# Moving a weight's low half and a unit's rotated sum to a later slot, and four gate buffers in the tail, in a linear-attention and feed-forward kernel

## The chip, the cores and the metric

The kernel runs on one core of one Trainium2 chip. The metric is the device time of one execution in microseconds (us), as the median of several runs. A core has five engines with an instruction stream each: TensorE (PE in the profile; its weight loads are PEld), VectorE (DVE), ScalarE (ACT), GpSimd (POOL) and SyncE (SP, which here only issues transfers). They wait for one another by semaphores alone, and each runs its own instructions in the order written.

## The reference

x is one sequence of 1024 rows of 256 numbers. All is float32.

```python
q = rope(x @ Wq.T)            # 16 heads of 128
k = rope(x @ Wk.T)            # 4 heads of 128, each shared by 4 heads of q
v = x @ Wv.T                  # 4 heads of 128
qf, kf = elu(q) + 1, elu(k) + 1
# causal, step by step: state += kf v^T; z += kf
o = (qf @ state) / (qf @ z + 1e-6)
x = layernorm(x + o @ Wo.T)
w1, w3, w2 = ternary(w1), ternary(w3), ternary(w2)     # hidden width 682
x = layernorm(x + (silu(x @ w1.T) * (x @ w3.T)) @ w2.T)
```

## The kernel before

**Split products.** TensorE multiplies in a reduced form of float32. To keep precision most operands are split in two: ScalarE copies a tile to its high half (rounded), and VectorE or GpSimd subtracts that from the tile, which gives the low half. A product is then three matmuls (high by low, high by high, low by high), or two where one side is ternary.

**Attention.** The sequence is worked in 4 pairs of 2 chunks of 128 rows. Each pair has 5 *units*: unit 5p is the keys of all 4 groups, and units 5p+1 to 5p+4 are the queries of one group each, 128 partitions by 4 heads by 256 rows. A unit u goes through these steps: `project` (TensorE, into PSUM `ps`), `swap_halves` (ScalarE, into `by_sin[u % 2]`), `times_sin` (GpSimd, L1540), `times_cos` (VectorE, L1069, into `by_cos[u % 2]`), `rotated` (VectorE, L1076: the sum of both), `exps` (ScalarE, L844), and `feature` (VectorE, L1087, which gives `qf` or, for keys, `kft`).

The work is an order written out by hand for each engine, in 32 *slots* (n = 8 pair + j; one slot is one group in one chunk). In slot n TensorE does `scores(n)` (L515 in the first pair), `items(n)` (pieces of the next pair's projections, L451), `out_project(n - 2)` (L599), in slots 6 and 7 of a pair `turn_k` (L502), then `turn_attn(n - 1)` (L572) and `attend(n)` (L551, L553, L557). VectorE begins a slot with `split_attn(n - 2)` (L1162, `at_lo`, which `out_project(n - 2)` needs), `normalise(n - 1)` (L1146 to L1156) and `mask(n)` (L1140, which `attend(n)` needs), and then does what is listed for slot j. The names of weights in the order code: `V` is Wv, `6` to `9` are the four pieces of Wo, and `split_weight(i)` on VectorE is the low half of piece i (L1059).

`project(8, 0)`, in slot 7 of the first pair, writes the PSUM banks that unit 7's product is read from by the cosine step, so it waits for `times_cos(7)`: `pe.wait_ge(v_cos, u)`. `turn_k(2)`, in slot 6, waits for `feature(5)`. GpSimd has little to do in these slots: `times_sin(6)` after unit 6's halves are swapped, then `times_sin(7)` after unit 7's.

**Feed-forward.** 4 blocks of 256 rows by 6 tiles of the hidden width (128, the last 42): tile i is `hidden(i)` (TensorE, L641, L634), silu on ScalarE (L914), `make_gate(i)` (VectorE, L1272, into `gate[i % 2]`), `split_gate(i)` (ScalarE, L794 `w_hi<-by_cos`), `gate_low(i)` (GpSimd, L1573), `down(i)` (TensorE, L667). `make_gate(i)` waits until the low half of tile i - 2 has been made, since both use one buffer. The last two tiles (22 and 23) are added by `last_down(s)` for each half s of the block's rows (L676 and L680), and VectorE then does `last_residual(s)` (L1326) and `last_variance(s)`, GpSimd a power, VectorE `last_normalise(s)`, and the output is stored. Before these, `row_stats2(2)` (L1304) and `row_variance2(2)` of the block ahead stand on VectorE.

Of the kernel before, what the change touches and what calls it, by code (L numbers as in the profile page):

```python
# [49 lines left out]
def build(nc, x_seq, x_t, wk_t, w_in, wo_t, w1_t, w3_t, w13_t, w2_t, w2_rest, masks, tables, out):  # L50
    with ExitStack() as ctx:
# [3 lines left out]
        def sem(name):  # L55
            return ctx.enter_context(nc.semaphore(name))
# [81 lines left out]
        g_lo = [g_at[:, HC + i, :] for i in range(HC)]  # L138
        tanh_h = [by_sin[0][:, 0, :], by_sin[0][:, 1, :]]
        gate_a = [by_sin[0][:, 2, :], by_sin[0][:, 3, :]]  # L140
        gate = [by_cos[0][:, 0, :], by_cos[0][:, 1, :]]
        r2 = [by_cos[i][:, 2:4, :] for i in range(2)]

        ps = ctx.enter_context(nc.psum_tensor("ps", [P, 8, 512], F32))
# [7 lines left out]
        def y2_ps(b, s):  # L152
            if b == PAIRS - 1:
                return ps[:, 7 if s else 3, 0:DM]
            return ps[:, 2, s * DM:(s + 1) * DM]
# [22 lines left out]
        LAST = PAIRS * HC - 1  # L178

        BY_SILU = 4  # L180

        def h_ps(i):
            return ps[:, H_BANK[i], :].rearrange("p (w t) -> p w t", w=2)
# [79 lines left out]
        f_ml = sem("last_rows_mean_ready")  # L263
        f_vl = sem("last_rows_variance_ready")
        v_o = sem("out_ready_by_dve")
        v_gl = sem("rest_gate_low_split")

        g_w = sem("weight_low_split_by_pool")
        g_sin = sem("unit_times_sin")
# [53 lines left out]
        def wait_gate_low(eng, i):  # L323

            b, j = divmod(i, HC)
            if j == HC - 1:
                eng.wait_ge(v_gl, b + 1)
            else:
                eng.wait_ge(f_gl, i + 1 - b)
# [86 lines left out]
        def _(pe):  # L416
# [252 lines left out]
                                                stop=False, skip_group_check=True)  # L669
                last.then_inc(f_d, 1)  # L670

            def last_down(s):

                y2, rows = y2_ps(PAIRS - 1, s), slice(s * P, (s + 1) * P)
                pe.wait_ge(f_g, LAST + 1)
                nc.tensor.matmul(y2, gate[LAST % 2][0:REST, rows], T2[0:REST, HC - 1, :].bitcast(F32),  # L676
                                 start=False, stop=False, skip_group_check=True)
                wait_gate_low(pe, LAST - 1)
                for m, gp in enumerate((g_hi, g_lo)):
                    last = nc.tensor.matmul(y2, gp[HC - 2][:, rows], T2[:, HC - 2, :], start=False, stop=m == 1,  # L680
                                            skip_group_check=True)
                last.then_inc(f_dl, 1)

            def items(n):
                pair, j = divmod(n, 8)
# [98 lines left out]
                hidden(i)  # L784
                down(i - 3)
            down(21)
            last_down(0)
            last_down(1)


        @block.scalar
        def _(act):
            def copy(out_ap, in_ap):
                return nc.scalar.activation(out_ap, in_ap, ACT.Copy)  # L794
# [125 lines left out]
            def split_gate(i):  # L920
                n = HID[i % HC]
                act.wait_ge(f_g, i + 1)
                if i >= HC:
                    act.wait_ge(f_d, i - HC + 1)
                copy(g_hi[i % HC][0:n, :], gate[i % 2][0:n, :]).then_inc(f_gh, 1)

            def normalise(b, s):
                act.wait_ge(f_nb, b + 1)
# [108 lines left out]
            tanh(18)  # L1037
            split_gate(16)
            split_gate(17)
            for i in range(19, 24):  # L1040
                tanh(i)
                split_gate(i - 1)
            normalise(2, 0)
            normalise(2, 1)
            act.wait_ge(v_o, 2)
# [4 lines left out]
        def _(dve):  # L1050
# [5 lines left out]
            def split_weight(i):  # L1056
                hi, lo = split_piece(i)
                dve.wait_ge(a_w, HIGH.index(i) + 1)
                nc.vector.tensor_tensor(lo, raw_piece(i), hi.bitcast(F32), ALU.subtract).then_inc(v_w, 1)  # L1059
# [199 lines left out]
            def make_gate(i):  # L1259
                n = HID[i % HC]  # L1260
                if i >= BY_SILU:
                    dve.wait_ge(f_th, i + 1)
                    silu, by = tanh_h, scale[0:n, 1:2]
                else:
                    dve.wait_ge(f_a, i + 1)
                    silu, by = gate_a, scale[0:n, 7:8]
                if i >= 2:
                    wait_gate_low(dve, i - 2)
                else:
                    dve.wait_ge(v_qf, unit(PAIRS - 1, 3) + 1)  # L1270
                h3 = h_ps(i)[UP:UP + n, 0, :] if i % HC == HC - 1 else h_ps(i)[:, 1, :]
                nc.vector.scalar_tensor_tensor(gate[i % 2][0:n, :], silu[i % 2][0:n, :], by,  # L1272
                                               h3, ALU.mult, ALU.mult).then_inc(f_g, 1)

            def rest_gate_low(i):
                dve.wait_ge(f_gh, i + 1)
                j = HC - 1
                nc.vector.tensor_tensor(g_hi[j][UP:UP + REST, :], gate[i % 2][0:REST, :],
                                        g_hi[j][0:REST, :].bitcast(F32), ALU.subtract).then_inc(v_gl, 1)

            def gates(*which):
                for i in which:
                    if i < BY_SILU:
                        silu_part(i)
                for i in which:
                    make_gate(i)
# [12 lines left out]
            def row_stats2(b):  # L1299
                dve.wait_ge(f_r, b + 1)  # L1300
                if b:
                    dve.wait_ge(f_nb, b)
                for s in range(2):
                    nc.vector.bn_stats(stats_b[:, s, :], r2[b % 2][:, s, :]).then_inc(f_bs, 1)  # L1304

            def row_variance2(b):
                for s in range(2):
                    dve.wait_ge(f_bs, 2 * b + s + 1)
                    nc.vector.bn_aggr(mv_b[:, s, :], stats_b[:, s, :]).then_inc(f_mv, 1)
                dve.wait_ge(f_mv, 2 * b + 2)  # L1310
                nc.vector.tensor_scalar(veps_b[:, :], mv_b[:, :, 1], LN_EPS, None, ALU.add).then_inc(f_ve, 1)
# [31 lines left out]
            def slot(n):  # L1343
# [38 lines left out]
                if j == 3:  # L1382
                    if pair == 0:
                        feature(3)
                    if pair == 0 or not more:
                        rotated(unit(pair, 4))
                    if more:
                        times_cos(nxt)
                    if pair == 0:
                        split_weight(V)  # L1390
                    if pair:
                        make_x1(pair - 1)
                    if pair == 1:
                        make_scales()
                if j == 4:
                    feature(unit(pair, 4))
                    if more and pair:
                        rotated(nxt)
                    if more:
                        times_cos(nxt + 1)  # L1400
                    if pair == 0:
                        rotated(nxt)
                if j == 5:
                    if more:
                        feature(nxt)
                        rotated(nxt + 1)
                    if 0 < pair < PAIRS - 1:
                        split_x1(pair - 1, misc_ps)
                if j == 6:
                    if pair == 0:  # L1410
                        feature(6)
                        split_weight(6)
                        times_cos(7)
                    elif more:
                        feature(nxt + 1)
                        if pair == 2:
                            ternary(0, raw1)
                        times_cos(nxt + 2)
# [82 lines left out]
            gates(20)  # L1501
            residual2(2)
            gates(21)
            gates(22)
            gates(23)
            row_stats2(2)
            row_variance2(2)
            last_residual(0)
            last_variance(0)
            last_residual(1)  # L1510
            shifts(2)
            last_variance(1)
            last_normalise(0)
            last_normalise(1)
# [3 lines left out]
        def _(pool):  # L1518
# [49 lines left out]
            def gate_low(i):  # L1568
                n = HID[i % HC]
                if n == REST:  # L1570
                    return
                pool.wait_ge(f_gh, i + 1)
                nc.gpsimd.tensor_tensor(g_lo[i % HC][0:n, :], gate[i % 2][0:n, :], g_hi[i % HC][0:n, :].bitcast(F32),  # L1573
                                        ALU.subtract).then_inc(f_gl, 1)

            def slot(n):
# [46 lines left out]
            gate_low(12)  # L1623
            power2(1)
            power(PAIRS - 1)
            for i in range(13, LAST):
                gate_low(i)
            power2(2)
            power_last(0)
# [46 lines left out]
```

## Time and profile before

| | |
|---|---|
| median of 3 runs | 267.93 us (267.88 to 268.22) |
| the profiled execution | 268.31 us |
| its span, first to last instruction | 266.5 us |
| TensorE busy | 258.9 us, 97% |
| VectorE busy | 210.4 us, 79% |
| ScalarE busy | 146.7 us, 55% |
| GpSimd busy | 131.9 us, 50% |
| mean granted TensorE clock | 0.992 of full speed |

The busy times come from one profiled execution, which took 268.31 us in all: 1.8 us of it lie outside the span. A row of a timeline gives a start and a length in us; VectorE's and ScalarE's neighbours overlap in these records by some 0.1 us, and matmuls by more, so that starts are compared with starts. An idle time is in square brackets with what ended it.

### The profile page before, as it was taken

What the parts mean: (1) busy time and instruction counts of PE and PEld (TensorE: products, weight loads), DVE (VectorE), ACT (ScalarE), POOL (GpSimd) and SP (SyncE); (2) the same over time, 40 slices, a digit from 0 to 9 for tenths busy, and PEclk for the clock granted to TensorE, in tenths of its full rate; (3) what the DMA queues carried; (4) which work ended last, traced back from release to release, by engine and by line L of the source; (5) the groups of instructions that cost most, each with busy time, mean ns of one, the idle gap of its engine ahead of it and who ended that gap; (6) DMA issues with size and microseconds to landing.
All of it is one profiled execution on the core that took longest, in us unless ns stands there. A gap on an engine that the chain in (4) does not pass through costs nothing.

```text
span 266.5 us, 5237 instructions
## 1 busy us (share of the span) xinstructions
PE 258.9 (97%) x1996; PEld 244.4 (92%) x1996; DVE 210.4 (79%) x390; ACT 146.7 (55%) x216; POOL 131.9 (50%) x89
## 2 busy tenths in 40 slices
PE   8999999989999999999999999999999999999992
PEld 7968888979999999999999999999999999999881
DVE  2876969998865979978949699899978859557565
ACT  4695777547454846392833554736264474434751
POOL 0896676704583264448525455194655416213452
PEclk9999999999999999999999999999999999999996
DMA  7944000503900010000000000000000000100102
GB/s 263 405 141 157 0 2 1 160 0 102 333 17 2 0 42 1 2 0 2 0 0 2 1 2 0 5 0 0 2 0 2 0 2 0 41 2 0 43 0 79
DMA packets 5796, 12.10 MB, mean 45 GB/s; under 512 B 546, under 2 KB 2572, under 8 KB 5772
## 3 DMA queue, kind: packets, MB, share of 16 engines
q1 hardware_dynamic: 5340, 11.12, 12.0%
q10 hardware_dynamic: 432, 0.66, 0.7%
q8 instruction: 16, 0.26, 0.4%
q14 instruction: 8, 0.07, 0.1%
HBM read 10.73 MB, written 1.05 MB: 44 GB/s over the span
## 4 chain that ended last, share of the span: by engine, by line
PE 93%; DVE 2%; ACT 2%; issue 1%; POOL 1%; POOLq 0%; ACTq 0%; DVEq 0%
PE ps L451 19%; PE ps L599 16%; PE ps L551 10%; PE ps L553 9%; PE ps L641 6%; PE ps L532 6%; PE ps L572 5%; PE ps L427 3%; PE ps L667 3%; PE ps L481 3%; PE ps L557 2%; PE ps L515 2%; PE ps L463 2%; PE ps L502 1%; PE ps L581 1%
## 5 line engine op out<-in xcount | busy, mean ns | idle before, releaser
L1540 POOL TENSOR_TENSOR by_sin<-by_sin,cos_sin 128x1024 f32<-128x1024 f32 x18 | 43.9, 2439 | 48.9 <-ACT by_sin L794 48.9
L794 ACT ACTIVATE by_sin<-ps 64x1024 f32<-64x1024 f32 (+1 forms) x40 | 39.1, 978 | 30.5 <-PE ps L451 29.6
L1545 POOL TENSOR_TENSOR q_lo<-qf,q_hi 128x512 fp32r<-128x512 f32 x24 | 36.2, 1510 | 30.0 <-ACT q_hi L794 30.0
L553 PE MATMUL ps<-state,qf 128*128 128x129 f32 x224 | 43.3, 275 | 0.0
L451 PE MATMUL ps<-xc_lo,w_hi 128*128 128x256 f32 x144 | 42.9, 298 | 0.0
L451 PE MATMUL ps<-xc_hi,w_lo 128*128 128x256 f32 x144 | 40.6, 282 | 0.0
L451 PE MATMUL ps<-xc_hi,w_hi 128*128 128x256 f32 x144 | 40.6, 282 | 0.0
L1069 DVE TENSOR_TENSOR by_cos<-ps,cos_sin 128x1024 f32<-128x1024 f32 x18 | 22.0, 1222 | 17.9 <-ACT by_sin L794 17.7
L553 PEld LDWEIGHTS ps<-state,qf 128*128 128x128 f32 x224 | 34.0, 192 | 0.0
L599 PE MATMUL ps<-wo_hi,at_lo 128*128 128x256 f32 x116 | 32.9, 284 | 1.0 <-DVE at_lo L1162 1.0
L599 PE MATMUL ps<-wo_lo,at_hi 128*128 128x256 f32 x116 | 32.7, 282 | 0.0
L599 PE MATMUL ps<-wo_hi,at_hi 128*128 128x256 f32 x116 | 32.6, 281 | 0.0
L1573 POOL TENSOR_TENSOR w_hi<-by_cos,w_hi 128x256 fp32r<-128x256 f32 x20 | 14.7, 743 | 34.1 <-ACT w_hi L794 34.1
L451 PEld LDWEIGHTS ps<-xc_lo,w_hi 128*128 128x128 f32 x144 | 27.3, 189 | 3.1 <-issue 2.1
L451 PEld LDWEIGHTS ps<-xc_hi,w_hi 128*128 128x128 f32 x144 | 27.3, 190 | 1.9 <-issue 1.1
L1076 DVE SCALAR_TENSOR_TENSOR by_cos<-by_cos,by_sin 128x1024 f32<-128x1024 f32 x18 | 27.0, 1502 | 1.8 <-POOL by_sin L1540 1.8
L844 ACT ACTIVATE qf<-by_cos,neg_one 128x1024 f32<-128x1024 f32 x15 | 17.3, 1152 | 19.5 <-PE ps L557 13.7
L451 PEld LDWEIGHTS ps<-xc_hi,w_lo 128*128 128x128 f32 x144 | 27.3, 190 | 0.0
L1162 DVE TENSOR_TENSOR at_lo<-ps,at_hi 128x512 fp32r<-128x512 f32 x29 | 19.8, 684 | 7.2 <-ACT at_hi L794 7.2
L794 ACT ACTIVATE at_hi<-ps 128x512 fp32r<-128x512 f32 x29 | 17.2, 592 | 14.9 <-PE ps L572 14.7
L551 PE MATMUL ps<-raw,probs 128*128 128x129 f32 x128 | 24.8, 275 | 0.0
L599 PEld LDWEIGHTS ps<-wo_hi,at_lo 128*128 128x128 f32 x116 | 21.8, 188 | 1.3 <-DVE at_lo L1162 1.2
(159 smaller groups left out, 669.4 us busy)
## 6 DMA issues: line engine op xcount, KB each, us to landing
raw_ffn<-wo_t SPq DMA_DIRECT2D x4, 512.0 KB, 3.3
raw_ffn<-w_t SPq DMA_DIRECT2D x3, 640.0 KB, 4.6
raw_ffn<-w_in SPq DMA_DIRECT2D x3, 512.0 KB, 7.7
xt<-x_t SPq DMA_DIRECT2D x4, 256.0 KB, 6.5
raw<-w_in SPq DMA_DIRECT2D x2, 512.0 KB, 6.1
x_all<-x_seq SPq DMA_DIRECT2D x2, 512.0 KB, 6.4
out<-x_all SPq DMA_DIRECT2D x7, 128.0 KB, 1.7
cos_sin<-tables SPq DMA_DIRECT2D x3, 256.0 KB, 4.5
```

The costliest lines, as they stand in the source:

```text
L451: last = nc.tensor.matmul(dst[:, h, :], wp[:, k, h * P:(h + 1) * P], xp[:, k, :], start=(k == 0 and m == 0), stop=(k == KT - 1 and m == 2))
L532: last = nc.tensor.matmul(score_ps, kp, qp, start=(m == 0), stop=(m == 2))
L551: last = nc.tensor.matmul(o, probs[:, h * P:(h + 1) * P], values, start=True, stop=chunk == 0)
L553: last = nc.tensor.matmul(o, qf[(GROUPS * pair + g) % 2][:, h, c * P:(c + 1) * P], state[:, g, 0:VW], start=False, stop=True)
L599: last = nc.tensor.matmul(y_ps[:, c, :], ap[:, h * P:(h + 1) * P], wp[:, hh, :], start=(hh == 0 and m == 0 and c == 0), stop=(hh == HEADS ...
L794: return nc.scalar.activation(out_ap, in_ap, ACT.Copy)
L844: nc.scalar.activation(dst, by_cos[u % 2][:, :, :], ACT.Exp, bias=neg_one[:, :]).then_inc(a_ex, 1)
L1069: nc.vector.tensor_tensor(by_cos[u % 2][:, :, :], unit_ps(u), table(pair, 0), ALU.mult).then_inc(v_cos, 1)
L1076: nc.vector.scalar_tensor_tensor(by_cos[u % 2][:, :, :].rearrange(flat), by_cos[u % 2][:, :, :].rearrange(flat), 1.0, by_sin[u % 2][:, :, ...
L1162: nc.vector.tensor_tensor(lo, at_ps, hi.bitcast(F32), ALU.subtract).then_inc(v_al, 1)
L1540: nc.gpsimd.tensor_tensor(by_sin[u % 2][:, :, :], by_sin[u % 2][:, :, :], sin, ALU.mult).then_inc(g_sin, 1)
L1545: nc.gpsimd.tensor_tensor(q_lo[n % 2][:, :, :], qf[(GROUPS * pair + g) % 2][:, :, c * P:(c + 1) * P], q_hi[n % 2][:, :, :].bitcast(F32), A ...
```

## The change

In the first pair, VectorE's list changes in slots 3 to 6. The low half of Wv leaves slot 3 for the end of slot 5. The rotated sum of unit 5 (the keys of the second pair) leaves slot 4 for slot 5, and `feature(5)` leaves slot 5 for slot 6. In the tail, tiles from 4 on use four gate buffers in place of two; the low half of tile 22 goes from GpSimd to VectorE (`last_gate_low`); ScalarE splits gate i - 1 before the silu of tile i for i from 19 to 22; `row_stats2(2)` moves ahead of gate 22 and `shifts(2)` ahead of `last_residual(0)`; and `last_down` does tile 22's high products of both halves first.

```diff
-        gate = [by_cos[0][:, 0, :], by_cos[0][:, 1, :]]
+        gate_at = [by_cos[0][:, 0, :], by_cos[0][:, 1, :]] + gate_a
+        def gate(i):
+            return gate_at[i % 4 if i >= BY_SILU else i % 2]
...
-            def last_down(s):
+            def last_down(part, s):
                 y2, rows = y2_ps(PAIRS - 1, s), slice(s * P, (s + 1) * P)
+                if part == "high":
+                    pe.wait_ge(f_gh, LAST)
+                    nc.tensor.matmul(y2, g_hi[HC - 2][:, rows], T2[:, HC - 2, :], start=False, stop=False,
+                                     skip_group_check=True)
+                    return
                 pe.wait_ge(f_g, LAST + 1)
...
-            last_down(0)
-            last_down(1)
+            for part in ("high", "low"):
+                for s in range(2):
+                    last_down(part, s)
...
-            for i in range(19, 24):
+            for i in range(19, LAST):
+                split_gate(i - 1)
                 tanh(i)
-                split_gate(i - 1)
+            tanh(LAST)
+            split_gate(LAST - 1)
...
-                if i >= 2:
+                if i >= BY_SILU + 4:
+                    wait_gate_low(dve, i - 4)
...
+            def last_gate_low():
+                i = LAST - 1
+                dve.wait_ge(f_gh, i + 1)
+                nc.vector.tensor_tensor(g_lo[i % HC][:, :], gate(i), g_hi[i % HC][:, :].bitcast(F32),
+                                        ALU.subtract).then_inc(v_gl, 1)
...
                     if more:
                         times_cos(nxt)
-                    if pair == 0:
-                        split_weight(V)
...
+                if j == 5:
                     if pair == 0:
                         rotated(nxt)
-                if j == 5:
-                    if more:
+                        rotated(nxt + 1)
+                        split_weight(V)
+                    elif more:
                         feature(nxt)
                         rotated(nxt + 1)
...
                 if j == 6:
                     if pair == 0:
-                        feature(6)
+                        feature(nxt)
+                        feature(nxt + 1)
                         split_weight(6)
                         times_cos(7)
...
             gates(21)
+            row_stats2(2)
             gates(22)
             gates(23)
-            row_stats2(2)
             row_variance2(2)
+            last_gate_low()
+            shifts(2)
             last_residual(0)
             last_variance(0)
             last_residual(1)
-            shifts(2)
```

On VectorE, from the mask of slot 5 to the cosine step of slot 6, before (`kft` is the keys' feature, unit 5, and `qf0` that of unit 6; `wo_lo` is the low half of Wo's first piece):

```order
63 L1140 TENSOR_TENSOR probs<-ps,const 128x512
64 L1087 SCALAR_TENSOR_TENSOR kft<-kft,by_cos1 128x1024
65 L1076 SCALAR_TENSOR_TENSOR by_cos0<-by_cos0,by_sin0 128x1024
66 L1162 TENSOR_TENSOR at_lo<-ps,at_hi 128x512
67 L1146 TENSOR_SCALAR den<-ps 128x4
68 L1149 TENSOR_TENSOR state<-ps,state 128x129
69 L1151 RECIPROCAL rden<-den 128x4
70 L1156 TENSOR_TENSOR attn<-ps,rden 128x512
71 L1140 TENSOR_TENSOR probs<-ps,const 128x512
72 L1087 SCALAR_TENSOR_TENSOR qf0<-qf0,by_cos0 128x1024
73 L1059 TENSOR_TENSOR wo_lo<-raw_ffn,wo_hi 128x1024
74 L1069 TENSOR_TENSOR by_cos1<-ps,cos_sin1 128x1024
```

The same place of the changed kernel, whose lines are numbered 9 higher:

```order
61 L1149 TENSOR_TENSOR probs<-ps,const 128x512
62 L1085 SCALAR_TENSOR_TENSOR by_cos1<-by_cos1,by_sin1 128x1024
63 L1085 SCALAR_TENSOR_TENSOR by_cos0<-by_cos0,by_sin0 128x1024
64 L1068 TENSOR_TENSOR w_lo<-raw,w_hi 128x1024
65 L1171 TENSOR_TENSOR at_lo<-ps,at_hi 128x512
69 L1165 TENSOR_TENSOR attn<-ps,rden 128x512
70 L1149 TENSOR_TENSOR probs<-ps,const 128x512
71 L1096 SCALAR_TENSOR_TENSOR kft<-kft,by_cos1 128x1024
72 L1096 SCALAR_TENSOR_TENSOR qf0<-qf0,by_cos0 128x1024
73 L1068 TENSOR_TENSOR wo_lo<-raw_ffn,wo_hi 128x1024
74 L1078 TENSOR_TENSOR by_cos1<-ps,cos_sin1 128x1024
```

Slot 5 now ends with three passes of 1024 columns where it had two, and slot 6 has three (71 to 73) ahead of the cosine step where it had two (72 and 73).

On VectorE in the tail, before, from the gate of tile 21 on (the first row is the gates of tiles 21 and 22, the next that of tile 23):

```order
340 L1272 SCALAR_TENSOR_TENSOR by_cos0<-by_sin0,scale,ps 128x256 x2
341 L1272 SCALAR_TENSOR_TENSOR by_cos0<-by_sin0,scale,ps 42x256
342 L1304 BN_STATS stats_b<-by_cos0 128x6 x2
343 L1309 BN_AGGR mv_b<-stats_b 128x2 x2
344 L1311 TENSOR_SCALAR veps_b<-mv_b 128x2
345 L1326 SCALAR_TENSOR_TENSOR by_cos1<-ps,scale,x_all 128x256
```

And of the changed kernel:

```order
341 L1286 SCALAR_TENSOR_TENSOR by_cos0<-by_sin0,scale,ps 128x256
342 L1325 BN_STATS stats_b<-by_cos0 128x6 x2
343 L1286 SCALAR_TENSOR_TENSOR by_sin0<-by_sin0,scale,ps 128x256
344 L1286 SCALAR_TENSOR_TENSOR by_sin0<-by_sin0,scale,ps 42x256
345 L1330 BN_AGGR mv_b<-stats_b 128x2 x2
346 L1332 TENSOR_SCALAR veps_b<-mv_b 128x2
347 L1299 TENSOR_TENSOR w_hi<-by_sin0,w_hi 128x256
348 L1338 SCALAR_TENSOR_TENSOR shift<-mv_b,rstd_b 128x2
349 L1347 SCALAR_TENSOR_TENSOR by_cos1<-ps,scale,x_all 128x256
```

The statistics (342) now stand ahead of the gates of tiles 22 and 23, and a low half (347) and a shift (348) stand between the variance and the first residual (349).

## Rows read from the trace of the kernel before

**Rows 1.** The page's first part: busy us, share of span, instructions.

```profile
PE 258.9 (97%) x1996; PEld 244.4 (92%) x1996; DVE 210.4 (79%) x390; ACT 146.7 (55%) x216; POOL 131.9 (50%) x89
```

**Rows 2.** Timeline of TensorE, slots 5 to 7: start, us, line, out<-in.

```profile
51.31 1.02 PE L515 MATMUL ps<-qf,x_all 128*128 128x512 f32 x2
...
54.78 0.39 PE L599 MATMUL ps<-wo_hi,at_lo 128*128 128x256 f32 x1 [1.01 <-DVE at_lo L1162]
...
56.32 0.60 PE L572 MATMUL ps<-const,attn 128*128 128x128 f32 x4
...
58.77 1.02 PE L515 MATMUL ps<-qf,x_all 128*128 128x512 f32 x2
...
61.05 0.28 PE L599 MATMUL ps<-wo_hi,at_lo 128*128 128x256 f32 x1
...
62.48 0.60 PE L502 MATMUL ps<-const,kft 128*128 128x128 f32 x4
...
64.47 1.02 PE L515 MATMUL ps<-qf,x_all 128*128 128x512 f32 x2
```

**Rows 3.** Timeline of VectorE, from slot 3's end into slot 6.

```profile
44.75 2.26 DVE L1059 TENSOR_TENSOR w_lo<-raw,w_hi 128x1024 fp32r<-128x1024 f32 x1
...
51.75 2.37 DVE L1076 SCALAR_TENSOR_TENSOR by_cos<-by_cos,by_sin 128x1024 f32<-128x1024 f32 x1
54.05 0.68 DVE L1162 TENSOR_TENSOR at_lo<-ps,at_hi 128x512 fp32r<-128x512 f32 x1
...
56.31 1.22 DVE L1087 SCALAR_TENSOR_TENSOR kft<-kft,by_cos 128x1024 f32<-128x1024 f32 x1
...
60.86 1.22 DVE L1087 SCALAR_TENSOR_TENSOR qf<-qf,by_cos 128x1024 f32<-128x1024 f32 x1
61.99 1.22 DVE L1059 TENSOR_TENSOR wo_lo<-raw_ffn,wo_hi 128x1024 fp32r<-128x1024 f32 x1
```

**Rows 4.** Timeline of ScalarE and of GpSimd in slots 4 to 6.

```profile
51.56 0.58 ACT L794 ACTIVATE at_hi<-ps 128x512 fp32r<-128x512 f32 x1
...
61.25 1.03 ACT L794 ACTIVATE by_sin<-ps 64x1024 f32<-64x1024 f32 x1 [1.07 <-PE ps L451]
...
50.65 2.39 POOL L1540 TENSOR_TENSOR by_sin<-by_sin,cos_sin 128x1024 f32<-128x1024 f32 x1 [1.37 <-ACT by_sin L794]
63.39 2.38 POOL L1540 TENSOR_TENSOR by_sin<-by_sin,cos_sin 128x1024 f32<-128x1024 f32 x1 [10.34 <-ACT by_sin L794]
```

**Rows 5.** Timeline: three meetings of a GpSimd and a VectorE pass.

```profile
171.40 1.28 POOL L1545 TENSOR_TENSOR q_lo<-qf,q_hi 128x512 fp32r<-128x512 f32 x1 [7.26 <-ACT q_hi L794]
171.46 2.57 DVE L1236 SCALAR_TENSOR_TENSOR w_hi<-raw_ffn,scale,xt 128x1280 fp32r<-128x1280 f32 x1
...
178.60 2.25 POOL L1545 TENSOR_TENSOR q_lo<-qf,q_hi 128x512 fp32r<-128x512 f32 x1
179.64 2.55 DVE L1236 SCALAR_TENSOR_TENSOR w_hi<-raw_ffn,scale,raw 128x1280 fp32r<-128x1280 f32 x1
...
73.08 2.37 POOL L1545 TENSOR_TENSOR q_lo<-qf,q_hi 128x512 fp32r<-128x512 f32 x1 [2.73 <-ACT q_hi L794]
73.10 1.22 DVE L1087 SCALAR_TENSOR_TENSOR qf<-qf,by_cos 128x1024 f32<-128x1024 f32 x1
```

**Rows 6.** Timeline of ScalarE, VectorE and GpSimd in the tail.

```profile
257.98 0.47 ACT L914 ACTIVATE by_sin<-ps,scale 42x256 f32<-42x256 f32 x1 [0.16 <-PE ps L634]
...
258.74 0.48 DVE L1272 SCALAR_TENSOR_TENSOR by_cos<-by_sin,scale,ps 42x256 f32<-42x256 f32 x1 [0.71 <-POOL w_hi L1573]
259.14 0.74 DVE L1304 BATCH_NORM_STATS2 stats_b<-by_cos 128x6 f32<-128x256 f32 x2
...
260.38 0.69 POOL L1561 TENSOR_TENSOR rstd_b<-veps_b,neg_half 128x2 f32<-128x2 f32 x1 [0.81 <-DVE veps_b L1311]
...
260.52 0.48 DVE L1326 SCALAR_TENSOR_TENSOR by_cos<-ps,scale,x_all 128x256 f32<-128x256 f32 x1 [0.22 <-PE ps L680]
```

**Rows 7.** A window behind the last matmul: length, busy, then granted clock.

```profile
262.50:263.00 0.50, 0.00 (x0) 0.00 (x0) 0.43 (x3) 0.50 (x2) 0.00 (x0) 0.50 0.00 0
```

More of the change, by code:

```diff
@@ L265, in build @@
         v_o = sem("out_ready_by_dve")
-        v_gl = sem("rest_gate_low_split")
+        v_gl = sem("gate_low_split_by_dve")
         g_w = sem("weight_low_split_by_pool")
@@ L325, in wait_gate_low @@
             b, j = divmod(i, HC)
-            if j == HC - 1:
+            if j == HC - 1 or i == LAST - 1:
                 eng.wait_ge(v_gl, b + 1)
@@ L670, in down @@
                 last.then_inc(f_d, 1)
-            def last_down(s):
+            def last_down(part, s):
                 y2, rows = y2_ps(PAIRS - 1, s), slice(s * P, (s + 1) * P)
+                if part == "high":
[3 more added lines that the diff above has]
+                    return
                 pe.wait_ge(f_g, LAST + 1)
-                nc.tensor.matmul(y2, gate[LAST % 2][0:REST, rows], T2[0:REST, HC - 1, :].bitcast(F32),
+                nc.tensor.matmul(y2, gate(LAST)[0:REST, rows], T2[0:REST, HC - 1, :].bitcast(F32),
                                  start=False, stop=False, skip_group_check=True)
                 wait_gate_low(pe, LAST - 1)
[L679 to L682, printed above, removed]
+                nc.tensor.matmul(y2, g_lo[HC - 2][:, rows], T2[:, HC - 2, :], start=False, stop=True,
+                                 skip_group_check=True).then_inc(f_dl, 1)
             def items(n):
@@ L924, in split_gate @@
                     act.wait_ge(f_d, i - HC + 1)
-                copy(g_hi[i % HC][0:n, :], gate[i % 2][0:n, :]).then_inc(f_gh, 1)
+                copy(g_hi[i % HC][0:n, :], gate(i)[0:n, :]).then_inc(f_gh, 1)
             def normalise(b, s):
@@ L1266, in make_gate @@
                     silu, by = gate_a, scale[0:n, 7:8]
-                if i >= 2:
+                if i >= BY_SILU + 4:
+                    wait_gate_low(dve, i - 4)
+                elif i >= 2 and i % 4 < 2:
                     wait_gate_low(dve, i - 2)
-                else:
+                elif 2 <= i < BY_SILU:
+                    wait_gate_low(dve, i - 2)
+                elif i < 2:
                     dve.wait_ge(v_qf, unit(PAIRS - 1, 3) + 1)
                 h3 = h_ps(i)[UP:UP + n, 0, :] if i % HC == HC - 1 else h_ps(i)[:, 1, :]
-                nc.vector.scalar_tensor_tensor(gate[i % 2][0:n, :], silu[i % 2][0:n, :], by,
+                nc.vector.scalar_tensor_tensor(gate(i)[0:n, :], silu[i % 2][0:n, :], by,
                                                h3, ALU.mult, ALU.mult).then_inc(f_g, 1)
@@ L1277, in rest_gate_low @@
                 j = HC - 1
-                nc.vector.tensor_tensor(g_hi[j][UP:UP + REST, :], gate[i % 2][0:REST, :],
+                nc.vector.tensor_tensor(g_hi[j][UP:UP + REST, :], gate(i)[0:REST, :],
                                         g_hi[j][0:REST, :].bitcast(F32), ALU.subtract).then_inc(v_gl, 1)
+            def last_gate_low():
[3 more added lines that the diff above has]
+                                        ALU.subtract).then_inc(v_gl, 1)
             def gates(*which):
@@ L1572, in gate_low @@
                 pool.wait_ge(f_gh, i + 1)
-                nc.gpsimd.tensor_tensor(g_lo[i % HC][0:n, :], gate[i % 2][0:n, :], g_hi[i % HC][0:n, :].bitcast(F32),
+                nc.gpsimd.tensor_tensor(g_lo[i % HC][0:n, :], gate(i)[0:n, :], g_hi[i % HC][0:n, :].bitcast(F32),
                                         ALU.subtract).then_inc(f_gl, 1)
@@ L1625, in _ @@
             power(PAIRS - 1)
-            for i in range(13, LAST):
+            for i in range(13, LAST - 1):
                 gate_low(i)
```

## The prediction

> **What bounds the kernel now.** I read the page's busy shares first: TensorE has work for 258.9 us of a span of 266.5 [rows 1], so an edit shows in the time only where it takes away or adds a wait of TensorE, or shortens what follows its last matmul. Then TensorE's timeline. It has one long wait in the attention: at 54.78 `out_project(3)` begins after 1.01 us of idle, ended by `at_lo` on VectorE [rows 2]. The wait costs more than its idle time, since the matmuls behind it start up again. From the scores' start to the first product behind `out_project` slot 5 takes 56.32 - 51.31 = 5.01 us, and slot 6, with the same matmuls and no wait, 62.48 - 58.77 = 3.71 [rows 2]. So the stall costs 1.30 us.
>
> VectorE's timeline says why `at_lo` is late. It starts at 54.05, and ahead of it stands `rotated(5)`, 51.75 for 2.37 us [rows 3], where the same kind of pass over 1024 columns takes 1.22 elsewhere (56.31, 60.86, 61.99). In that time GpSimd has `times_sin(6)`, 50.65 to 53.04 [rows 4]; `rotated(5)` ends 1.08 us after that. A VectorE pass with two operands from SBUF and a GpSimd pass do not run at once here: one waits for the end of the other. Passes that read PSUM (`at_lo`, masks, cosine steps) are not held up.
>
> The rule of the Trainium skill for this is on the page "SBUF — State Buffer", section "Who interferes with whom": a VectorE instruction with two SBUF inputs and a GpSimd instruction that reads SBUF exclude each other, and the one that issues first has the shared ports to its end. What it would make of the change stands below.
>
> **The change, slots 3 to 5.** Without Wv's low half at 44.75 (2.26 us [rows 3]) slot 4 on VectorE is early, but its last step, the cosine step of unit 6, waits for ScalarE's swap as before, so nothing is won up to about 51.8. With `rotated(5)` gone, `split_attn(3)` comes next. Its high half on ScalarE is done at 51.56 + 0.58 = 52.14 [rows 4], so it starts at about 52.18, 1.87 earlier than 54.05. It ends at 52.9, before TensorE wants it at 54.78 - 1.30 = 53.5 (an estimate). The stall goes: -1.30.
>
> **Slot 5 to slot 6 on VectorE.** From `at_lo` to the first long pass of a slot are 56.31 - 54.05 = 2.26 us, and long passes follow one another at 61.99 - 60.86 = 1.13 [rows 3]. So `rotated(5)` starts at 52.18 + 2.26 = 54.44, `rotated(6)` at 55.57, Wv's low half at 56.70 (GpSimd is idle from 53.04 on, so each takes 1.22), and slot 6 begins at 57.83. With 2.26 again `feature(5)` is at 60.09, `feature(6)` at 61.22 to 62.44, and the low half of Wo's first piece would start at 62.35. Then `times_cos(7)` follows, for which `project(8, 0)` in slot 7 waits. Slot 6 has one long pass more ahead of it than before, so the work that was moved is no longer hidden there.
>
> **Who is next to the ports.** TensorE is 1.30 us earlier in slot 6. ScalarE's swap of unit 7 follows `project(7, 1)` with no other wait, so it goes from 61.25 to 59.95, and GpSimd's `times_sin(7)` from 63.39 to 62.09 [rows 4]. Before, it came after the low half of Wo (61.99 to 63.21 [rows 3]) and met nothing. Now it comes while `feature(6)` holds the ports, 0.26 us ahead of the low half. [rows 5] show three such meetings. At 178.60 GpSimd is ready behind one VectorE pass, and VectorE's next pass, back to back at 179.64, takes 2.55: GpSimd went first. At 171.40 GpSimd leads by 0.06 and VectorE waits (2.57). At 73.08 it leads by 0.02 and is the one to wait (2.37 for what takes 1.28). A lead of 0.26 is beyond these, so I take GpSimd first. It runs from the end of `feature(6)` for 2.38 us, to about 64.75. The low half of Wo ends 1.08 later at 65.83, as `rotated(5)` did; `times_cos(7)` starts 0.09 before that and ends at 66.96.
>
> TensorE: from the end of `at_lo` (54.73) to the end of the 12 matmuls that waited for it were 56.32 - 54.73 = 1.59 us [rows 2, 3]. So `out_project(5)` starts at 66.96 + 1.59 = 68.55. Before it started 61.05 - 58.77 = 2.28 after the scores' 64.47, at 66.75 [rows 2]. TensorE is then **1.80 us later** than before, the stall that went included. `turn_k(2)` is wanted at about 61.2 and gets `kft` at 61.35; what that costs (0.2 at most) lies inside the larger wait. Slot 7's other needs (`at_lo`, the mask) are ready two steps ahead of their matmuls, and behind it TensorE has no idle time that could take the delay up until the tail.
>
> By the skill's rule in "Who interferes with whom" the lead alone decides, GpSimd has it, and the term is the same 1.80. The 0.02 us of the third meeting show that a lead in the records is not quite one in the chip. The page "Perfetto Trace Analysis", section "GPSIMD Instruction", calls a GpSimd instruction's recorded span unreliable, which is a reason to leave VectorE a fair chance. No run here yet shows this meeting.
>
> Bounds for the term: below, VectorE first, -0.45 (worked out under the rivals); above, about 0.4 more, if the long passes leave later by the unshown waits between them.
>
> **The tail.** The last product chain hangs on VectorE's `last_residual(0)` at 260.52 [rows 6]; from there to the end VectorE runs without a pause that TensorE causes, and nothing behind it changes. Gate 23 starts at 258.74 after a wait for GpSimd; its silu is done at 257.98 + 0.47 = 258.45, so with four buffers it starts at 258.5. GpSimd's power began 260.38 - 258.74 = 1.64 after that gate, with the two statistics (0.74, 0.66 start to start) between. Without them it starts at 258.5 + 0.98 = 259.46 and ends 0.69 later at 260.15; the shift (0.15) now stands ahead of the residual, so the residual starts at 260.3. TensorE's side is ready before: VectorE's low half of tile 22 is done at about 259.8, and one matmul behind it at 260.2. Gain 0.2; between 0 (VectorE's low half and GpSimd's power in each other's way) and 0.3 (gate 23's whole wait). I take 0.15. The wait of `down(21)` goes too, but it was not what the residual hung on. The other gates have no buffer wait that TensorE feels.
>
> Four gate buffers, the order of silu and split, and the earlier statistics otherwise cost nothing: the silu of tile 21 is some 0.2 later behind a split, and TensorE's queue of `down` products covers that.
>
> **Sum.** 268.31 + 1.80 - 0.15 = 269.96 for the profiled execution, which lay 0.38 above the median of 267.93. So 269.6 us as a median, slower by 0.6%.
>
> **The rivals.**
> - *VectorE keeps the ports* (faster; decided where GpSimd's lead of 0.26 is gone: `times_sin(7)` 0.3 later, or VectorE 0.3 earlier). The low half of Wo is at 62.35, `times_cos(7)` at 63.48 to 64.71, and `out_project(5)` at 64.71 + 1.59 = 66.30, 0.45 before the old 66.75. With the tail: 267.93 - 0.45 - 0.15 = 267.3. For it speaks that the lead comes from six added durations; against it, that all six are measured and the meetings go GpSimd's way from 0.06 on.
> - *The clock falls in the gap.* TensorE would stand idle for about 2.8 us in slot 7. Behind the last matmul the granted clock is 0.50, that is 1.2 GHz [rows 7], so idleness does bring it down; whether 2.8 us do, no row shows. If so, matmuls after the gap run slower for a time. Slot 6 takes 64.47 - 58.77 = 5.7 us of matmuls; if such a stretch ran at half speed it would cost 5.7 more, if no part of it, 0. I take a third, 2 us: 271.6.
> - *The moved work is hidden anyway* (all or most of both terms cancel): the cosine step would have to end within 0.2 us of where TensorE wants it, at 64.1. That needs both the ports for VectorE and a shorter slot 5. Then 266.5 to 267. I see no row for it.
>
> **How the numbers follow.** Forecast 0.50, with a range of its own of 269.1 to 270.1; VectorE first 0.18; the clock falls 0.20; the third 0.02; the rest, 0.10, for sizes in between, half of it close to no change. A difference under 0.2% (0.5 us) can't be told from none here. Faster: 0.18 + 0.02 = 0.20; same 0.05; slower 0.75. The range runs from just below the VectorE-first case, 267.2, up to 271.8, which takes in the clock's case.
>
> **What would show it.** In the profile after, with TensorE 1.3 us early in slots 5 and 6: no wait of `out_project(3)` for `at_lo`; `times_sin(7)` starting near 62.1 and ending near 64.8; Wo's low half with a length of about 3.4 us; a wait of L451 for `by_cos` of 2.5 to 3 us near 67; the residual of the last rows 0.15 closer to the last `hidden`. A length of 1.22 for Wo's low half would prove the forecast wrong at the meeting; so would a `times_sin(7)` of 3.4. A granted clock under 1.00 behind 67 would be the second rival.

## The result, and the profile after

The changed kernel takes 270.83 us (269.98 to 271.72, 5 runs) against 268.06 of the kernel before (267.88 to 268.61, 5 runs): a ratio of 1.0107, 95% interval 1.009 to 1.0124, so 2.9 us slower by the ratio and 2.8 between the medians. The profiled execution took 270.67 us with a span of 268.9. In the changed kernel TensorE's lines are numbered 3 higher in these slots, VectorE's 9, ScalarE's 7 and GpSimd's 23.

TensorE's timeline of the changed kernel, slots 5 to 7 (start, us, line, out<-in, idle before it in square brackets), answers to [rows 2]:

```profile
50.57 1.02 PE L518 MATMUL ps<-qf,x_all 128*128 128x512 f32 x2
...
54.30 0.60 PE L575 MATMUL ps<-const,attn 128*128 128x128 f32 x4
...
56.74 1.02 PE L518 MATMUL ps<-qf,x_all 128*128 128x512 f32 x2
...
60.35 0.28 PE L602 MATMUL ps<-wo_lo,at_hi 128*128 128x256 f32 x1
60.66 0.66 PE L505 MATMUL ps<-const,kft 128*128 128x128 f32 x4
...
62.70 1.02 PE L518 MATMUL ps<-qf,x_all 128*128 128x512 f32 x2
66.32 0.52 PE L454 MATMUL ps<-xc_lo,w_hi 128*128 128x256 f32 x1 [2.60 <-DVE by_cos L1078]
66.65 0.42 PE L454 MATMUL ps<-xc_hi,w_hi 128*128 128x256 f32 x1
66.86 0.41 PE L454 MATMUL ps<-xc_hi,w_lo 128*128 128x256 f32 x1
...
69.82 0.28 PE L602 MATMUL ps<-wo_hi,at_hi 128*128 128x256 f32 x1
69.94 0.28 PE L602 MATMUL ps<-wo_lo,at_hi 128*128 128x256 f32 x1
...
70.77 0.60 PE L505 MATMUL ps<-const,kft 128*128 128x128 f32 x4
```

The wait of slot 5 is gone: from the scores to L575 are 54.30 - 50.57 = 3.73 us, where [rows 2] have 5.01. In its place stands one of 2.60 us in slot 7, for unit 7's cosine step. And behind it the matmuls start 0.21 us apart (66.65, 66.86), up to about 69.8, where they are 0.12 apart again (69.82, 69.94). All starts here are 0.74 earlier than in [rows 2], since slot 5 itself begins at 50.57 and not at 51.31; that comes from the first microseconds, below.

Three windows of the changed kernel (columns: window, its length, busy us and instructions of PE, PEld, DVE, ACT, POOL, then the granted clock, the share of the DMA engines, GB/s) answer to [rows 7]:

```profile
61.50:66.30 4.80, 2.23 (x15) 1.41 (x14) 4.80 (x4) 2.36 (x4) 4.80 (x2) 1.00 0.03 5
66.30:69.70 3.40, 3.38 (x16) 3.40 (x17) 3.25 (x7) 0.00 (x0) 2.21 (x2) 0.51 0.94 348
69.70:73.00 3.30, 3.30 (x31) 3.30 (x31) 0.45 (x1) 1.59 (x3) 0.00 (x0) 0.99 1.07 368
```

The granted clock is about half, 1.2 GHz, in the 3.4 us behind the gap, and 2.4 GHz before and after. It was still 1.00 while TensorE stood idle (the first window holds the gap) and fell as the projection began. The matmuls of 256 columns then start 0.21 us apart; the same matmuls at the full clock are 0.12 apart.

VectorE, GpSimd and ScalarE of the changed kernel in the same stretch answer to [rows 3, 4]:

```profile
51.42 0.69 DVE L1171 TENSOR_TENSOR at_lo<-ps,at_hi 128x512 fp32r<-128x512 f32 x1 [0.34 <-ACT at_hi L801]
...
53.71 2.35 DVE L1085 SCALAR_TENSOR_TENSOR by_cos<-by_cos,by_sin 128x1024 f32<-128x1024 f32 x2
55.97 1.22 DVE L1068 TENSOR_TENSOR w_lo<-raw,w_hi 128x1024 fp32r<-128x1024 f32 x1
...
60.52 1.22 DVE L1096 SCALAR_TENSOR_TENSOR qf<-qf,by_cos 128x1024 f32<-128x1024 f32 x1
61.65 3.39 DVE L1068 TENSOR_TENSOR wo_lo<-raw_ffn,wo_hi 128x1024 fp32r<-128x1024 f32 x1
64.96 1.21 DVE L1078 TENSOR_TENSOR by_cos<-ps,cos_sin 128x1024 f32<-128x1024 f32 x1
...
61.36 2.60 POOL L1563 TENSOR_TENSOR by_sin<-by_sin,cos_sin 128x1024 f32<-128x1024 f32 x1 [9.08 <-ACT by_sin L801]
```

Both rotated sums now take 2.35 us together (53.71, x2). The low half of Wo's first piece takes 3.39 in place of 1.22, because GpSimd's product with the sines, ready at 61.36 while `feature(6)` ran, came first. This is the meeting of the prediction.

The tail of the changed kernel answers to [rows 6]:

```profile
260.49 0.47 ACT L921 ACTIVATE by_sin<-ps,scale 42x256 f32<-42x256 f32 x1 [0.42 <-PE ps L637]
...
260.99 0.48 DVE L1286 SCALAR_TENSOR_TENSOR by_sin<-by_sin,scale,ps 42x256 f32<-42x256 f32 x1 [0.41 <-ACT by_sin L921]
...
262.74 0.16 DVE L1338 SCALAR_TENSOR_TENSOR shift<-mv_b,rstd_b 128x2 f32<-128x2 f32 x1 [0.58 <-POOL rstd_b L1584]
262.94 0.48 DVE L1347 SCALAR_TENSOR_TENSOR by_cos<-ps,scale,x_all 128x256 f32<-128x256 f32 x1
```

The last gate waits for its silu and no longer for GpSimd, and the residual starts 262.94 - 260.49 = 2.45 us behind the start of that silu, where it was 260.52 - 257.98 = 2.54 [rows 6]: 0.09 us nearer.

### The profile page after: what moved, and what is told of

Read it like the earlier page. It is cut to its first block, busy times and chain, and to the rows that moved or that the text cites. A ratio compares the mean times of both kernels' runs of the same rounds, so it can differ in the third digit from the quotient of the medians.

```text
span 268.9 us, 5235 instructions
## 1 busy us (share of the span) xinstructions
PE 259.8 (97%) x1996; PEld 245.2 (91%) x1996; DVE 211.8 (79%) x391; ACT 146.6 (55%) x216; POOL 130.4 (48%) x88
## 4 chain that ended last, share of the span: by engine, by line
PE 72%; DVE 3%; POOL 1%; issue 1%; ACT 0%; POOLq 0%; ACTq 0%
PE ps L602 15%; PE ps L454 13%; PE ps L554 8%; PE ps L556 8%; PE ps L644 7%; PE ps L535 6%; PE ps L575 4%; PE ps L670 3%; PE ps L484 3%; PE ps L560 2%; DVE wo_lo L1068 1%; PE ps L505 1%; PE ps L637 1%; PE ps L612 1%; DVE by_cos L1078 0%
## 5 line engine op out<-in xcount | busy, mean ns | idle before, releaser
L1568 POOL TENSOR_TENSOR q_lo<-qf,q_hi 128x512 fp32r<-128x512 f32 x24 | 35.1, 1463 | 34.5 <-ACT q_hi L801 34.4
L454 PE MATMUL ps<-xc_hi,w_lo 128*128 128x256 f32 x144 | 41.2, 286 | 0.0
L454 PE MATMUL ps<-xc_hi,w_hi 128*128 128x256 f32 x144 | 41.2, 286 | 0.0
L454 PEld LDWEIGHTS ps<-xc_hi,w_hi 128*128 128x128 f32 x144 | 27.9, 194 | 1.7 <-issue 0.9
L454 PEld LDWEIGHTS ps<-xc_hi,w_lo 128*128 128x128 f32 x144 | 27.9, 194 | 0.0
L1085 DVE SCALAR_TENSOR_TENSOR by_cos<-by_cos,by_sin 128x1024 f32<-128x1024 f32 x18 | 25.5, 1419 | 1.8 <-POOL by_sin L1563 1.8
L1165 DVE TENSOR_TENSOR attn<-ps,rden 128x512 f32<-128x512 f32 x32 | 22.1, 692 | 1.1
L554 PE MATMUL ps<-v,probs 128*128 128x129 f32 x128 | 22.8, 275 | 0.0
```

What stands on the lines that cost most here:

```text
L454: last = nc.tensor.matmul(dst[:, h, :], wp[:, k, h * P:(h + 1) * P], xp[:, k, :], start=(k == 0 and m == 0), stop=(k == KT - 1 and m == 2))
L554: last = nc.tensor.matmul(o, probs[:, h * P:(h + 1) * P], values, start=True, stop=chunk == 0)
L1085: nc.vector.scalar_tensor_tensor(by_cos[u % 2][:, :, :].rearrange(flat), by_cos[u % 2][:, :, :].rearrange(flat), 1.0, by_sin[u % 2][:, :, ...
L1165: nc.vector.tensor_tensor(attn[:, :].rearrange("p (b h d) -> p b h d", b=2, h=2), o_ps[:, :, :, 0:HD], rb, ALU.mult).then_inc(v_at, 1)
L1568: nc.gpsimd.tensor_tensor(q_lo[n % 2][:, :, :], qf[(GROUPS * pair + g) % 2][:, :, c * P:(c + 1) * P], q_hi[n % 2][:, :, :].bitcast(F32), A ...
```

## The experiments

Start-up differs from execution to execution, so a profile is read in two pieces that don't hold it: *slots 5 to 7*, from the scores' start in slot 5 (L515, L518) to the second set of key transposes (L502, L505), and *the rest*, from there to the end of the span. In the kernel before these are 68.19 - 51.31 = 16.88 and 266.5 - 68.19 = 198.31 us; in the changed kernel 70.77 - 50.57 = 20.20 and 268.9 - 70.77 = 198.13. A span is known to 0.1 us, and so is the rest. The ratio is that of several runs to the kernel before on the same chip; where the text gives it in us, it is the ratio's distance from 1 times the kernel before, which can differ by 0.2 us from the distance of the medians.

| kernel | slots 5 to 7 | the rest | ratio (95%) |
|---|---|---|---|
| before | 16.88 | 198.31 | |
| changed | 20.20 | 198.13 | 1.0107 (1.009 to 1.0124) |
| e1, slots only | 20.21 | 198.29 | 1.0101 (1.0075 to 1.0126) |
| e2, tail only | 16.88 | 198.13 | 0.9992 (0.998 to 1.0003) |
| e3, changed, gap filled | 18.68 | 198.14 | 1.0057 (1.0043 to 1.0072) |
| e4, changed, VectorE first | 16.52 | 198.24 | 0.9983 (0.9971 to 0.9996) |
| e5, sum moved, Wv not | 16.06 | 198.13 | 0.9966 (0.9956 to 0.9976) |
| e6, Wv moved only | 17.25 | 198.26 | 1.0035 (1.0021 to 1.0049) |
| e9, the same again | 17.26 | 198.23 | 1.0018 (1.0006 to 1.003) |
| e7, changed, Wo's half later | 16.69 | 198.18 | 0.999 (0.9977 to 1.0002) |
| e8, e5 with one step of ScalarE later | 15.78 | 198.16 | 0.9956 (0.994 to 0.9973) |

**e1 and e2: the two halves of the change apart.** e1 has the edits to VectorE's slots 3 to 6 and the old tail; e2 has the old slots and all the rest of the change.

> Only the moves in slots 3 to 6; the tail is that of before. Theory (the loss comes from the cosine step of unit 7, 1.8 us later because GpSimd has the shared ports, plus about 1.4 us of matmuls at the lower clock behind the gap): the time is that of the changed kernel plus the tail's 0.15, about 271.0 us, 2.9 over the kernel before. Rival (part of the loss comes from the tail's four buffers and new order): 1 us or more below the changed kernel, under 270.

> Only the tail and the gate buffers; slots 3 to 6 are those of before. Theory: 0.1 to 0.3 us faster than the kernel before, 267.9 to 267.7, the first residual of the last rows some 0.2 us closer to the last hidden product. Rival (the tail costs): slower by 0.5 us or more.

e1 took 271.1 us, the whole loss. Slots 5 to 7 are as long as in the changed kernel, with the same wait (2.59 us). e2 took 268.11 against 268.17: its ratio can't be told from no change, but the rest is 0.18 us shorter in its profile, and in all kernels with the new tail it is 198.13 to 198.24 where the old tail has 198.23 to 198.31. So the tail gives some 0.1 us, at most 0.2, and costs nothing; no ratio shows it by itself.

**e3: filling the gap.** Eleven more products in slot 7, ahead of the projection that waits; their result is not used.

```diff
                 elif j == 7 and more:
+                    if n == 7:
+                        pe.wait_ge(a_kn, 3)
+                        for _ in range(11):
+                            nc.tensor.matmul(misc_ps[:, 0:P], ones[:, :], ones[:, :], start=True, stop=True)
                     project(nxt + 3, 0)
```

> The changed kernel with 11 extra float32 products of 128 by 128 by 128 in slot 7 ahead of the first half of unit 8's projection, in a PSUM bank that is free there; their result is not used. Theory (the clock falls because TensorE idles in the gap, and costs about 1.45 us behind it): the extra products lie in the wait and cost nothing, the granted clock stays at 1.00 and the matmuls behind the gap start 0.12 us apart, so the time falls by 1.3 to 1.5 us to about 269.4. Rival (the matmuls behind the gap are slow for another reason, such as the loads by DMA that run beside them): they stay 0.21 us apart, and the time stays at 270.8 or rises.

It took 269.66 us; the ratio is 0.0050 lower than the changed kernel's, which is 1.3 us. In the record each of the 11 products is two matmuls (x22). TensorE of e3, the scores of slot 7 and what follows, and then a window of e3 behind the gap:

```profile
62.72 1.02 PE L518 MATMUL ps<-qf,x_all 128*128 128x512 f32 x2
63.58 2.62 PE L728 MATMUL ps<-ones 128*128 128x128 f32 x22
66.33 0.36 PE L454 MATMUL ps<-xc_lo,w_hi 128*128 128x256 f32 x1
66.53 0.28 PE L454 MATMUL ps<-xc_hi,w_hi 128*128 128x256 f32 x1
66.65 0.28 PE L454 MATMUL ps<-xc_hi,w_lo 128*128 128x256 f32 x1
```

```profile
66.30:69.70 3.40, 3.37 (x29) 3.40 (x29) 3.28 (x7) 0.00 (x0) 2.23 (x2) 1.00 0.95 353
```

The projection starts at the same time as in the changed kernel (66.33 for 66.32), so the products lay in the wait; but the clock stays at 1.00 and the matmuls start 0.12 apart. The DMA engines are as busy as in the changed kernel's window (0.95 for 0.94), so they are not what made it slow. Slots 5 to 7 are 20.20 - 18.68 = 1.52 us shorter: that is the price of the clock. What is left over the kernel before is 18.68 - 16.88 = 1.80 us, the term of the prediction.

**e4: VectorE first at the meeting.** GpSimd's product of unit 7 waits for the low half of Wo's first piece:

```diff
                 if j == 6 and more:
+                    if pair == 0:
+                        pool.wait_ge(v_w, 2)
                     times_sin(nxt + 2)
```

> The changed kernel, but GpSimd's product with the sines of unit 7 waits until VectorE has made the low half of Wo's first piece. Theory (the two exclude each other at the SBUF ports, and GpSimd came first): that low half takes 1.22 us again in place of 3.39, unit 7's cosine step ends 2.2 us sooner, TensorE's gap shrinks from 2.6 us to about 0.5, the clock stays at 1.00, and the time is 267.3 to 267.6, 0.5 under the kernel before. Rival (the low half was long for a reason of its own, or the delayed GpSimd pass is wanted at once by another): the low half stays above 3 us or a new wait of 1 us or more for GpSimd appears, and the time stays above 268.5.

It took 267.81 against 268.17, a ratio of 0.9983, which is 0.46 us. VectorE, GpSimd and TensorE of e4:

```profile
62.53 1.21 DVE L1068 TENSOR_TENSOR wo_lo<-raw_ffn,wo_hi 128x1024 fp32r<-128x1024 f32 x1
...
63.82 2.38 POOL L1563 TENSOR_TENSOR by_sin<-by_sin,cos_sin 128x1024 f32<-128x1024 f32 x1 [10.66 <-DVE wo_lo L1068]
...
65.02 0.36 PE L454 MATMUL ps<-xc_lo,w_hi 128*128 128x256 f32 x1 [0.42 <-DVE by_cos L1078]
```

One wait, put in GpSimd's way, takes 20.20 - 16.52 = 3.68 us off: the low half is 1.21 again, the gap 0.42 in place of 2.60, and the clock does not fall. The order of two instructions on two other engines was worth all of the loss. The time is 0.46 us under the kernel before, where 0.5 was expected; slots 5 to 7 are 0.36 shorter.

**e5 and e6: which of the moves does what.** e5 is the changed kernel with Wv's low half back in slot 3; e6 the kernel before with only that low half at the end of slot 5.

```diff
# e5, against the changed kernel
+                    if pair == 0:
+                        split_weight(V)
                     if pair:
                         make_x1(pair - 1)
...
                         rotated(nxt + 1)
-                        split_weight(V)
```

```diff
# e6, against the kernel before
-                    if pair == 0:
-                        split_weight(V)
                     if pair:
                         make_x1(pair - 1)
...
                         feature(nxt)
                         rotated(nxt + 1)
+                    if pair == 0:
+                        split_weight(V)
```

> The changed kernel with the low half of Wv back in slot 3, so that only the rotated sum and the feature of unit 5 (and the tail) are changed against the kernel before. Theory (three long passes ahead of unit 7's cosine step are one too many; with two, the low half of Wo's first piece starts at about 61.2, ahead of GpSimd's pass at 62.1): no wait for at_lo in slot 5, no wait for by_cos in slot 7, 1.3 us less in slots 5 to 7 and 0.1 in the tail, so 266.8 us, 1.4 under the kernel before. Rival (moving the sum is itself what makes unit 7's step late, through unit 5's later feature): a wait of 0.5 us or more in slot 6 or 7, and 267.5 or more.

> The kernel before with only the low half of Wv moved to the end of slot 5. Theory (the stall of slot 5 comes from the rotated sum that is held up behind GpSimd, and Wv's low half only takes room ahead of unit 7's cosine step): the 1.0 us wait for at_lo stays, unit 7's cosine step ends at about 65.4 and the time is 0.2 to 0.5 over the kernel before. Rival (Wv's low half was what made at_lo late): the wait for at_lo goes or halves, and the time falls.

e5 took 266.79 against 267.92, a ratio of 0.9966: 0.9 us faster than the kernel before, so the moved sum is what helps and the moved low half what hurts. VectorE, GpSimd and TensorE of e5:

```profile
57.38 0.69 DVE L1171 TENSOR_TENSOR at_lo<-ps,at_hi 128x512 fp32r<-128x512 f32 x1 [0.56 <-ACT at_hi L801]
...
61.93 1.22 DVE L1068 TENSOR_TENSOR wo_lo<-raw_ffn,wo_hi 128x1024 fp32r<-128x1024 f32 x1
...
62.10 3.29 POOL L1564 TENSOR_TENSOR by_sin<-by_sin,cos_sin 128x1024 f32<-128x1024 f32 x1 [9.06 <-ACT by_sin L801]
...
64.43 0.36 PE L454 MATMUL ps<-xc_lo,w_hi 128*128 128x256 f32 x1 [0.21 <-DVE by_cos L1078]
```

VectorE leads here by 0.17 and GpSimd is the one that takes longer (3.29). But the low half is at 61.93 and not at 61.2: slot 6 on VectorE waited 0.56 for `at_hi`, which ScalarE makes behind the exponential of unit 5. And the cosine step still lets the projection go late: slot 7 takes 67.37 - 63.20 = 4.17 us, where it took 68.19 - 64.47 = 3.72 [rows 2]. So the 1.3 us expected were 0.82 in these slots.

e6 was slower, as expected, and kept its wait for `at_lo` (1.01 us). VectorE and TensorE of e6:

```profile
63.84 1.22 DVE L1069 TENSOR_TENSOR by_cos<-ps,cos_sin 128x1024 f32<-128x1024 f32 x1
...
65.21 0.36 PE L451 MATMUL ps<-xc_lo,w_hi 128*128 128x256 f32 x1
```

The projection starts 0.15 us behind the end of the cosine step (65.06), as it does in the changed kernel (66.32 behind 66.17): the step releases it, though it comes so soon behind the scores that no idle time is recorded. All of e6's 0.37 us lie in slot 7 (68.14 - 64.05 = 4.09 for 3.72). They are inside the 0.2 to 0.5 expected, but the ratio of 1.0035 is 0.9 us. So it was run again:

> The kernel with only the low half of Wv moved, once more, since its ratio of 1.0035 is more than the 0.37 us by which its profiled slots 5 to 7 are longer. Theory (the rest is the spread of the first 64 matmuls, which take 7.6 to 8.4 us from run to run): the ratio falls to 1.001 to 1.002. Rival (moving Wv's low half costs something more that the profile of slots 5 to 7 does not hold): the ratio is 1.003 or more again.

The ratio fell to 1.0018 (0.5 us), with 17.26 in its profile; the intervals of the two overlap. The surplus of the first was spread.

The two moves do not add up. In slots 5 to 7 the sum alone gives 0.82 and the low half alone costs 0.37, which would be 0.45 us less; together they cost 20.20 - 16.88 = 3.32. In e5 VectorE leads at the meeting by 0.17 us and in e6 by 0.24 (62.71 and 62.95); only with both moves does GpSimd lead.

**e7: Wo's low half behind the cosine step.**

```diff
                         feature(nxt + 1)
-                        split_weight(6)
                         times_cos(7)
+                        split_weight(6)
```

> The changed kernel with the low half of Wo's first piece behind unit 7's cosine step in place of ahead of it. Theory: the cosine step no longer waits for the ports and ends at about 63.6, so TensorE's gap ahead of unit 8 and the lower clock go; but that low half is still held up by GpSimd, to about 65.8, and now stands ahead of at_lo of slot 7, which TensorE wants at 65.7: a wait of 0.5 to 0.8 us for at_lo appears, and the time is 0.2 to 0.5 under the kernel before, not 1.4. Rival (nothing behind the cosine step is wanted soon): no new wait, and 266.9.

It took 267.76 against 267.92, a ratio of 0.999, which can't be told from no change; slots 5 to 7 are 0.19 us shorter, where 0.2 to 0.5 was expected for the whole. VectorE and TensorE of e7:

```profile
63.25 2.27 DVE L1068 TENSOR_TENSOR wo_lo<-raw_ffn,wo_hi 128x1024 fp32r<-128x1024 f32 x1
65.44 0.68 DVE L1171 TENSOR_TENSOR at_lo<-ps,at_hi 128x512 fp32r<-128x512 f32 x1
...
66.17 0.39 PE L602 MATMUL ps<-wo_hi,at_lo 128*128 128x256 f32 x1 [0.55 <-DVE at_lo L1171]
```

The gap ahead of unit 8 is gone, and the wait moved to `at_lo` of slot 7, as expected: the low half was still held up (2.27), now ahead of another instruction that TensorE wants. A gap of 0.55 does not bring the clock down either.

**e8: one step more.** e5, with ScalarE's exponential of unit 5 behind the high half of slot 6:

```diff
-                if j == 5 and more:
+                if j == 5 and more and pair:
                     exps(nxt)
                 if j == 6 and more:
+                    if pair == 0:
+                        exps(nxt)
                     exps(nxt + 1)
```

> The kernel with only the rotated sum of unit 5 moved (and the tail), and ScalarE's exponential of unit 5 behind the high half that slot 6 of VectorE begins with, in place of ahead of it. Theory (in the kernel without this edit VectorE waited 0.56 us for that high half, which stood behind the exponential; this made the keys' feature late for its transposes and left 0.2 us of wait at unit 7's cosine step): both waits go, slots 5 to 7 take 1.3 us less than in the kernel before (15.6 from the scores of slot 5 to the second set of key transposes, where it has 16.9), and the time is 1.4 to 1.5 us under the kernel before, a ratio of 0.9945. Rival (the later exponential makes the keys' feature late in its place): a wait on kft or for by_cos stays, and the ratio is 0.9965 as without the edit.

It took 266.87 against 268.03, a ratio of 0.9956: 1.2 us under the kernel before. Slots 5 to 7 took 66.94 - 51.16 = 15.78, 0.28 less than in e5 and 0.2 more than expected. VectorE and TensorE of e8:

```profile
62.63 1.22 DVE L1080 TENSOR_TENSOR by_cos<-ps,cos_sin 128x1024 f32<-128x1024 f32 x1
...
63.99 0.36 PE L454 MATMUL ps<-xc_lo,w_hi 128*128 128x256 f32 x1
```

The wait for `at_lo` is gone, and no idle time for `by_cos` is recorded. But the projection still starts 0.14 us behind the end of the cosine step (63.85), and slot 7 takes 66.94 - 63.05 = 3.89 us for 3.72: this 0.17 is the 0.2 that was missing. The ratios of e8 and e5 (0.9966) have intervals that overlap, so only the profile tells them apart. e8 is the fastest version that was run, beside e5.

## Why the prediction was right about the ports and short by the clock

- **The stall of slot 5 goes, -1.30.** Right: slot 5 is 5.01 - 3.73 = 1.28 us shorter, and `at_lo` at 51.42 waited only for its high half on ScalarE, as said.
- **Three long passes uncontended in slot 5.** Right: 2.35 for the two sums, 1.22 for the low half.
- **GpSimd first at the meeting.** Right. It was forecast with a lead of 0.26 us; it had 61.65 - 61.36 = 0.29. The low half took 3.39 (3.4 forecast). e4 shows that the order of the two passes is the cause; what they share can't be seen in a trace. The rule of the Trainium skill, "SBUF — State Buffer", section "Who interferes with whom", is that a VectorE instruction with two SBUF inputs and a GpSimd instruction that reads SBUF exclude each other at shared ports and the first has them. The traces agree: 3.39 us here where 1.22 is the pass's own, and in e5, where VectorE led by 0.17, GpSimd took 3.29 for 2.38. The prediction left VectorE a chance because the Trainium skill, "Perfetto Trace Analysis", section "GPSIMD Engine Instruction", calls a GpSimd instruction's recorded span unreliable; here the recorded starts told both meetings rightly. The lower bound, VectorE first, was -0.45; e4, where GpSimd was made to wait, measures -0.36.
- **The term of +1.80.** Right with the clock held up: e3 has 18.68 - 16.88 = 1.80. The wait of `turn_k(2)`, taken at 0.2 at most inside the larger one, was there and cost 0.26: slot 6 took 62.70 - 56.74 = 5.96 us, where [rows 2] have 64.47 - 58.77 = 5.70.
- **The clock.** Here the sum failed. It left the clock at 2.4 GHz behind a gap of 2.8 us, and gave its fall 0.20 and about 2 us as a rival. It fell, and cost 1.52 us (e3). For the profiled execution the terms close with it: 268.31 + 1.80 - 0.15 + 1.52 - 0.74 (the earlier start of slot 5) = 270.74, and 270.67 was measured. Of the 5 runs of the changed kernel and the 6 of e1, nine show a mean clock of 0.985 to 0.987 and two, the fastest of each (269.98 and 269.2 us), 0.993: so the clock probably kept up in the gap of these two, which were not profiled. The rows ahead of the prediction could not settle this. In the kernel before the last matmul ends near 261.5 and the granted clock is 0.50 from 262.5 [rows 7], which reads as if idleness brought it down within a microsecond. But the eleven profiles differ widely there: the clock falls 0.3 us (e1) to 3.3 us (e6) behind the last matmul, in ten of them within 2.3 us. In e6 it was still 1.00 over the 3.0 us from 261.60 to 264.60, which hold no matmul. In the gap it fell 2.6 us behind the last matmul in the changed kernel and 2.7 in e1. So such a gap brings the clock down in some executions and not in others, in most of them here, and the fall belonged in the sum with more than 0.20.
- **The tail, -0.15.** Right in size, in part by luck: the rest is 0.18 us shorter in the profiles of e2 and of the changed kernel, but the residual, from which the term was worked out, came only 0.09 nearer to the last silu and not 0.2. It was bound by GpSimd's power and the shift, as worked out; the power took 0.79 us for 0.69, while VectorE's low half of tile 22 ran beside it (261.75 to 262.17; the power from 261.92). Where the other 0.09 lies is open, and it is within what a span is known to.
- **The rivals.** That all would be hidden was wrong. That VectorE has the ports was wrong of this kernel, and e4 is what it would be. The clock's fall came true on top of the forecast, at 1.52 us where a third of a slot, 2 us, was taken.

## What to carry to other kernels

An engine that is made earlier also brings forward what it releases: ask of each such transfer or pass which shared resource it will meet, and count its lead over the neighbour in tenths of a microsecond. Count how many long passes stand ahead of the next step that the bound engine waits for; moved work is hidden only as long as that number stays under the slack. And price a gap of TensorE at more than its length: here 2.6 us of idleness cost 1.5 more at the lower clock in nine of eleven executions, going by their mean clock.

## What the runs showed that was not expected

- The clock behind a gap: after idle times of 0.42 (e4), 0.55 (e7) and 1.01 us (before, [rows 2]) the matmuls went on 0.12 us apart; after 2.60 us the granted clock was 0.51 for 3.4 us. What lies between was not tried; behind the last matmul of a kernel the clock fell after anything from 0.3 to 3.3 us, so one profile does not give the idleness that it takes.
- The first 64 matmuls of a run differ much between executions of equal code. They took from 7.64 to 8.44 us in eleven profiles, which moves all that follows. In e2 and in e4, whose TensorE runs the same instructions there:

```profile
4.37 7.64 PE L430 MATMUL ps<-xt,raw 128*128 128x128 f32 x64
```

```profile
4.39 8.44 PE L430 MATMUL ps<-xt,raw 128*128 128x128 f32 x64
```

The runs of the kernel before spread over 0.7 us in one set and 1.4 in another, so the start can be much of it, and effects under 0.3 us were read from pieces of the profile that leave the start out.
